# The gate/up weights of a unit asked for in ScalarE's queue of transfers instead of SyncE's

**Profile.** The page is one execution under the profiler, slowest core; times in us unless marked ns, Lnnn a source line. Parts: engine busy times, 40 slices in busy tenths (PEclk is TensorE's granted clock), DMA queues, the critical chain, the costliest instruction groups (busy, mean ns, idle before and its releaser), DMA issues. The chain is left out here.

```text
span 2606.3 us, 33359 instructions
## 1 busy us (share of the span) xinstructions
PE 2569.8 (99%) x12792; PEld 2125.6 (82%) x12792; DVE 1607.3 (62%) x2256; ACT 758.9 (29%) x1104; POOL 874.3 (34%) x886
## 2 busy tenths in 40 slices
PE   7999999999999999999999999999999999999999
PEld 6888888888888888888887887888788788878887
DVE  6555445545455466655656546775887687676667
ACT  4333333333333332211213112222322322232222
POOL 1244434444444313424334233222222322222223
PEclk9999999999999999999999999999999999999999
DMA  5133333444544429779688696775577568645654
GB/s 168 66 118 129 123 139 113 120 126 128 134 113 126 128 98 328 248 254 307 219 294 267 241 304 217 274 258 206 210 268 240 198 226 289 220 169 222 236 196 137
DMA packets 286025, 511.94 MB, mean 196 GB/s; under 512 B 132944, under 2 KB 181200, under 8 KB 272080
## 3 DMA queue, kind: packets, MB, share of 16 engines
q1 hardware_dynamic: 285904, 510.35, 57.7%
HBM read 406.73 MB, written 103.55 MB: 196 GB/s over the span
## 5 line engine op out<-in xcount | busy, mean ns | idle before, releaser
L430 PE MATMUL ps<-XCh,WU 128*128 128x512 f32 x1512 | 589.6, 390 | 8.0 <-DVE U L1300 5.4
L431 PE MATMUL ps<-XCl,WU 128*128 128x512 f32 x1512 | 588.3, 389 | 0.0
L432 PE MATMUL ps<-XCh,WU 128*128 128x512 f32 x1512 | 588.3, 389 | 0.0
L740 POOL TENSOR_TENSOR hh<-C 128x512 f32<-128x512 f32 x108 | 152.1, 1408 | 805.0 <-ACT C L936 805.0
L731 POOL TENSOR_TENSOR UTl<-hh,UTh 128x512 fp32r<-128x512 f32 x216 | 294.6, 1384 | 337.0 <-ACT UTh L899 337.0
L430 PE MATMUL ps<-WD,UTh 128*128 128x512 f32 x864 | 338.4, 392 | 11.0 <-DVE res L1236 9.8
L430 PEld LDWEIGHTS ps<-XCh,WU 128*128 128x128 f32 x1512 | 283.8, 188 | 71.7 <-DVE U L1300 7.1
L432 PE MATMUL ps<-WD,UTl 128*128 128x512 f32 x864 | 337.4, 391 | 0.0
L431 PE MATMUL ps<-WD,UTh 128*128 128x512 f32 x864 | 337.4, 390 | 0.0
L432 PEld LDWEIGHTS ps<-XCh,WU 128*128 128x128 f32 x1512 | 283.8, 188 | 58.8
L431 PEld LDWEIGHTS ps<-XCl,WU 128*128 128x128 f32 x1512 | 283.9, 188 | 58.6
(11 more groups left out here) (137 smaller groups left out, 3766.4 us busy)
## 6 DMA issues: line engine op xcount, KB each, us to landing
WU<-wu_dram SPq DMA_DIRECT2D x108, 1792.0 KB, 7.3
WD<-wd_dram SPq DMA_DIRECT2D x216, 512.0 KB, 5.3
xT_dram<-stage SPq DMA_DIRECT2D x56, 256.0 KB, 5.0
stage<-xT_dram SPq DMA_DIRECT2D x56, 256.0 KB, 8.7
xt<-L_attn_hidden_states SPq DMA_DIRECT2D x32, 256.0 KB, 2.6
x_dram<-rc SPq DMA_DIRECT2D x32, 256.0 KB, 2.0
wu_dram<-stage SPq DMA_DIRECT2D x64, 128.0 KB, 2.2
wu_dram<-bl SPq DMA_DIRECT2D x64, 128.0 KB, 2.1
```

Source lines behind the costliest of these rows:

```text
L430: pe.matmul(dst, lh, rh, start=start, stop=False, skip_group_check=True)
L431: pe.matmul(dst, lh, rl, start=False, stop=False, skip_group_check=True)
L432: return pe.matmul(dst, ll, rh, start=False, stop=stop, skip_group_check=True)
L740: pool.tensor_tensor(hh[:, s % 2, u, 1], C21[:], C22[:], ALU.mult).then_inc(hh2_ok, 1)
```

**Old kernel.**

- time, median of 3 runs: 2608.76 us (2605.42 to 2613.22)
- the profiled execution: 2608.08 us, span 2606.3 us, granted TensorE clock 0.998
- TensorE matmul (PE) busy: 2569.8 us, 99%
- TensorE weight load (PEld): 2125.6 us, 82%
- VectorE (DVE): 1607.3 us, 62%
- ScalarE (ACT): 758.9 us, 29%
- GpSimd (POOL): 874.3 us, 34%
- DMA: 511.94 MB, 57.7% of the time of 16 engines
- `WU` transfers: 108 of 1792.0 KB, median 7.3 us from issue to landing
- `WD` transfers: 216 of 512.0 KB, median 5.3 us

**Computes.**

```python
    x = L0_attn_hidden_states
    x = x + _L0_attn_ref(_layernorm(x, axis=-1), ...)
    x = x + _L0_ffn_ref(_layernorm(x, axis=-1), L0_ffn_w_gate, L0_ffn_w_up, L0_ffn_w_down)
    # end of _L0_attn_ref
        h = rmsnorm(residual, mlp_norm_w)
        y = h @ gate_w
        gate, y = jnp.split(y, 2, axis=-1)
        h = gate * jax.nn.sigmoid(gate) * y @ down_w
        return residual + h
    # _L0_ffn_ref
        h = jax.nn.silu(jnp.einsum('bsh,hi->bsi', x, w_gate)) * jnp.einsum('bsh,hi->bsi', x, w_up)
        h_sparse = _sparsify_2to4(h)
        return jnp.einsum('bsi,ih->bsh', h_sparse, w_down)
```

**Modification.** The helper that asks for `WU` takes the engine as an argument. Units 0 and 1 are still asked for by SyncE; the other 106 requests go from SyncE's program to ScalarE's, between the unit's first silu (and, in the last unit of a macro, the first conversions for the next macro) and its second silu. The wait for the seventh product goes with them.

```diff
+        def load_up(eng, n):
+            eng.dma_start(WU[:, n % 2].rearrange("p a c j n -> p (a c j n)").bitcast(F32),
+                          wu_dram[weights_at(n)].rearrange("p a c j n -> p (a c j n)")).then_inc(wu_in[n % 2], 16)
...
-            def load_up(n):
-                sp.dma_start(WU[:, n % 2].rearrange("p a c j n -> p (a c j n)").bitcast(F32),
-                             wu_dram[weights_at(n)].rearrange("p a c j n -> p (a c j n)")).then_inc(wu_in[n % 2], 16)
...
-            load_up(0)
-            load_up(1)
+            load_up(sp, 0)
+            load_up(sp, 1)
...
-                if n + 2 < UNITS:
-                    sp.wait_ge(prod_ps, 7 * n + 7)
-                    load_up(n + 2)
                 after = downs_after(n)
...
+                if n + 2 < UNITS:
+                    act.wait_ge(prod_ps, 7 * n + 7)
+                    load_up(act, n + 2)
                 act.wait_ge(sum_ok, 5 * n + 5)
                 act.activation(C21[:], C21[:], ACT.Silu).then_inc(sg2_ok, 1)
```

**Predicted.** TensorE was taken to bound the kernel, busy 2569.8 of 2606.3 us. Minus 0 to 1.4 us for transfers plus 0 to 2 us at the turns between macros gave 2608 us, between 2602 and 2615.

**After the run.** New time over old: 1.0091, so slower.

| | before | changed kernel |
|---|---|---|
| time, median of 6 runs | 2612.55 us (2605.42 to 2614.26) | 2635.08 us (2629.24 to 2643.61) |
| profiled execution | 2608.08 us, span 2606.3 us | 2636.08 us, span 2634.1 us |
| granted TensorE clock, mean | 0.998 | 0.994 |

The changed kernel is slower: ratio 1.0091, 95% interval 1.0071 to 1.0111, some 23 us. The page of the profile after: the span, TensorE's busy time and the queues of transfers (queue, packets, MB, share of the 16 engines' time).

The account below looks back on a forecast made before the run.

Parts of the forecast that it names:

- the gate/up weights had nothing to give back: Feed-forward stages: TensorE waited only 0.3 us for gate/up and 1.1 us for down weights, so quicker weights return at most 1.4 us.
- a request from ScalarE is free: Before the second silu: a request of about 0.32 us fits in ScalarE's idle time, which was 5.29 us there.
- The turns between macros: At the seven turns between macros, where ScalarE is busy, the moved requests were to add 0 to 2 us.
- the next half of x some 9 us earlier: In a macro's first units SyncE, freed of its wait, requests x ahead of the weights, shortening the weights' landing a little.
- the weights are asked for at the same moment as before: All 106 moved requests stay gated by the unit's last product, so their time of asking does not change.
- stays as it was: Slack in a macro's first units stays thin: 10.3 us between requests against landings of 7.3 us median, 13.8 worst.
- one term for transfers: In the sum, TensorE's direct waits for weight transfers were to shrink by 0 to 1.4 us.
- The rival named: Two queues share 16 DMA engines; gate/up landings of 12 us cost some 30 us, 2640 us in all; slower given 10%.

**Why the prediction was wrong.**

The forecast was no change, 2608 us and at the most 2615; the kernel took 2635.08 us, 0.9% more.

**The main cause.** The read of x lands later, because the weights no longer stand behind it in one queue. In unit 8 of each macro the next unit's weights (1792 KB) are asked for while the read of the next macro's turned x (2 MB, asked for in unit 7) is still under way. In one queue the weights went behind it. In a queue of their own their packets of 14 KB alternated with the last packets of 2 KB of the read: in the second macro 59 of the read's 1024 packets were left at 1229 us and took until 1236.6, where before the last one started at 1229.6. VectorE's wait for that read rose from 40.5 to 65.9 us over the seven turns between macros, nearly all of it in the second to the fourth, and TensorE, which needs VectorE's `U2` right behind it, waited 23.7 us instead of 5.4. Moving only the eight requests of unit 8 gave the whole loss (ratio 1.0084); moving all, but holding those of unit 8 until the read had landed, took it away (1.0009). Why a few DMA engines seem to have packets of the read left when the others are through stays open.

**What was right.** The forecast held that the gate/up weights had nothing to give back, and that a request from ScalarE is free. Both were so. TensorE's waits for both kinds of weights had been 1.4 us in all. A request on ScalarE took 0.33 us (at 1222.94), and the second silu that follows it at 1223.69 had still to wait for VectorE (ScalarE was idle for 2.87 us before it). The turns between macros did not suffer: the wait for `res` is 9.8 us in both. SyncE did ask for the next half of x some 9 us earlier, as forecast (1110.42 instead of 1119.52), and its landing went from a median of 9.6 to 7.2 us; but neither that nor its absence shows in the time, for with SyncE's wait put back the kernel was as slow (ratio 1.0097).

**The step that failed.** The forecast said "the weights are asked for at the same moment as before", and so the slack "stays as it was"; other transfers were not looked at. The moments were the same; the place in the order was not. The sum had one term for transfers, "minus 0 to 1.4 us", and it counted only what TensorE waits for directly: it put VectorE's wait for the read of x, and TensorE's wait behind it, at nothing. They cost 25.4 us of VectorE's and 18.3 us of TensorE's time. The transfer that mattered was one that the change doesn't touch. Two rows of the profile before, not used in the prediction, point to it: VectorE waited 40.5 us for the read of x, in seven places, and TensorE already waited 5.4 us for the addition that makes `U2` (L1300), in four of these turns, up to 2.3 us at a time. In those turns the chain had no slack left. In three of them the read came later, and TensorE's wait went from 1.0, 1.0 and 2.3 us to 6.2, 6.3 and 8.6 us; in the fourth the read came sooner and the wait was gone.

**The rival named had the sharing right and the victim wrong.** The forecast's strongest way to a loss was that two queues on 16 engines would make the gate/up weights land later and cost 30 us in the first two units of each macro. Their median landing went only from 7.3 to 7.6 us, and TensorE waited 0.9 us for them, once. That its price, 2640 us, is near the measured time is chance.

**The size.** The profiled span grew by 27.8 us: 18.3 us more waiting for L1300, 1.1 us more for transfers of weights (2.5 against 1.4), and 8.2 us more busy time for the same 12792 matmuls. The last is nearly all the clock: in the 6.2 us wait at 1235 to 1241 us it fell to 1.2 GHz and came back at about 1246 us, while matmuls took 0.63 instead of 0.39 us. The same came with the waits of 6.3 and 8.6 us in the next two macros; half of TensorE's busy time at 1.2 GHz in these three places is 7.6 us (an estimate of what the clock cost there). The prediction had no term for this.

The Trainium skill, "DMA: Bandwidth & Descriptors", section "Queues, rings and completion order", says that each DMA engine goes round robin among the queues that have work for it, a packet at a time. The trace agrees: from 1229.9 to 1234.5 us each of 35 packets of the read was followed within 0.01 us by a packet of the weights, and only then, some 0.6 us later, by the next group of the read's. The trace doesn't name the DMA engine of a packet, so the alternation on each one is inferred from the times.

**What to carry to other kernels.**

In this kernel one queue was also a priority: the weights, asked for behind the read, never got between its packets. Before a transfer is moved to another engine's queue, list what stands ahead of it in the old one and who waits for that, through VectorE as well as directly; here 8 requests of 106 decided it. If it has to move, hold it behind the urgent transfer's landing where the two overlap: that cost nothing measurable here, though the engine that holds it stands still meanwhile (TensorE waited for ScalarE once, 2.8 us).

**What the runs showed of the hardware.**

- Two queues alternated by packets and not by bytes: beside packets of 14 KB in the other queue, packets of 2 KB, 0.08 us each, started only every 0.6 us or so where the two alternated (1229.9 to 1234.5 us of the changed kernel).
- A request did not start at once where the queues were full: the weights asked for at 1222.94 us in a queue of their own had their first packet at 1227.9. With the request held until the read had landed (1233.03 us) it started at 1234.0. What held the first one back was not looked for.
- The second queue added no speed where the engines were full: with one queue 1.96 MB moved from 1223 to 1231 us, with two 1.29 + 0.72 = 2.01 MB; the weights came 14.2 us after their request instead of 13.8.
- A pause of TensorE can cost more than its length. After the wait of 6.2 us the clock stood at 1.2 GHz (granted 0.50) until about 1246 us, almost 5 us after work had begun again; after a wait of 1.03 us at the same place in the kernel before it stayed at 2.4 GHz. A wait of 2.4 us in the kernel before, at about 1836 us, was also followed by a fall (granted 0.57 from 1838 to 1842 us, 1.00 before and behind).
- A request on ScalarE's queue took 0.33 us, as on SyncE's, and delayed nothing where ScalarE was idle (1222.94 us, with 2.87 us of idle time there).
